# Decoder of two layers on eight cores: gates of the experts applied to the products' results, scores and masks in tiles, first loads and orders planned anew

## The diff under test

- **Experts.** `m_weighted`, `m_weighted_out`, the turning, storing and loading of the gate weights go. TensorE multiplies the ungated input with each expert's weights into a bank of its own (16 products of 2 chunks, as before 8 groups of 4); VectorE adds the bank, times the gate, to the sum (`m_gated`). The output projections come 2 experts a product of 512 columns, gated the same way into two sums (`m_out_gated`).
- **Scores.** The query is no longer split into even and odd heads; the keys are (`kk`). One product covers 256 columns on 32 rows, and four such products in turn take the four groups of 32 rows. The mask is written by 16 small products (32 rows by 32 columns of TensorE, only the key columns from 32n on).
- **Values.** `values_summed` runs in one piece, its four groups of 32 columns in turn, instead of two halves of two groups.
- **Loads.** The first weights (keys first) and a slice of the constants come ahead of the rest, in other order and queues.
- **Orders.** All tables and the idle products are new: C and M steps stand in other places, M0's experts among A1's second attention.

```diff
-                def scores(S, step, k, kt):
-                    pe.wait_ge(const_sb, 3)
-                    for pair in ((0, 1), (2, 3)):
-                        b = {}
-                        for g in pair:
-                            b[g] = opened(step, S.prob[k], g + 1, g)
-                            nc.tensor.matmul(b[g][:, :], ident_b[:, :], mask_b[:, :].unsqueeze(1).broadcast_to([P, 4, P]), start=True, stop=False,
-                                             skip_group_check=True)
-                        for c in range(KC):
-                            for par, q in enumerate((S.qe, S.qo)):
-                                for g in pair:
-                                    r = slice(32 * g, 32 * g + 32)
-                                    o = (2 * c + par) * P
-                                    last = c == KC - 1 and par == 1
-                                    mm = nc.tensor.matmul(b[g][:, o:o + P], q[r, c, :], kt(r, c), start=False, stop=last,
-                                                          tile_position=(32 * g, 0), skip_group_check=True)
...
+                def scores(S, step, k, kk):
+                    pe.wait_ge(const_sb, 2)
+                    b = [opened(step, S.prob[k], g + 1, g) for g in range(G)]
+                    for n in range(G):
+                        rows = slice(32 * n, 32 * n + 32)
+                        for g in range(G):
+                            r = slice(32 * g, 32 * g + 32)
+                            keys = b[g][rows, :].rearrange("p (h k) -> p h k", h=4)[:, :, 32 * n:P]
+                            nc.tensor.matmul(keys, ident4_b[r, :], mask4_b[r, 0:P - 32 * n].unsqueeze(1).broadcast_to([32, 4, P - 32 * n]),
+                                             start=True, stop=False, tile_position=(32 * g, 32 * n), skip_group_check=True)
+                    for c in range(KC):
+                        for g in range(G):
+                            r = slice(32 * g, 32 * g + 32)
+                            mm = nc.tensor.matmul(b[g][:, 2 * c * P:2 * (c + 1) * P], S.q[r, c, :], kk(r, c), start=False, stop=c == KC - 1,
+                                                  tile_position=(32 * g, 0), skip_group_check=True)
...
-                def values_summed(S, step, k, half, done, v):
-                    pe.wait_ge(S.probT_sb[k], nth(S.probT_sb[k], 2 * half + 2))
+                def values_summed(S, step, k, done, v):
+                    pe.wait_ge(S.probT_sb[k], nth(S.probT_sb[k], G))
...
-                            for g in (2 * half, 2 * half + 1):
+                            for g in range(G):
...
-                def m_experts(n):
-                    g, c = n // KC, n % KC
...
-                    pe.wait_ge(M.wx_sb, nth(M.wx_sb, n + 1))
-                    b = opened("M e.0", M.core_sb, 1) if n == 0 else bank("M e.0")
-                    for j in range(G):
-                        mm = nc.tensor.matmul(b[:, 0:3 * H0], M.wx[:, n % RING, j * P:(j + 1) * P], wmoe[:, g, c, j, :],
-                                              start=(n == 0 and j == 0), stop=(n == 2 * G - 1 and j == G - 1))
+                def m_experts(e):
+                    g, j = e // G, e % G
...
+                    pe.wait_ge(M.xT_sb, nth(M.xT_sb, 1))
+                    b = opened(f"M e.{e}", M.qkv_sb, e + 1)
+                    for c in range(KC):
+                        mm = nc.tensor.matmul(b[:, 0:3 * H0], M.xT[:, c, :], wmoe[:, g, c, j, :], start=(c == 0), stop=(c == KC - 1))
...
-                def m_out(g):
...
-                    for j in range(G):
-                        mm = nc.tensor.matmul(b[:, 0:D], M.wbc[:, g, j * P:(j + 1) * P], wmo[:, G * g + j, :],
-                                              start=(g == 0 and j == 0), stop=(g == G - 1 and j == G - 1))
+                def m_out(n):
...
+                    b = opened(f"M o.{n}", M.out_sb, 2 * n + 2)
+                    nc.tensor.matmul(b[:, :], M.aoT[:, :], wmo[:, 2 * n:2 * n + 2, :], start=True, stop=True).then_inc(M.mo_ps, 1)
...
+                def m_gated(e):
+                    dve.wait_ge(M.ex_ps, nth(M.ex_ps, e + 1))
+                    if e == 0:
+                        dve.wait_ge(M.w16_sb, nth(M.w16_sb, 1))
+                        v = nc.vector.tensor_scalar(M.qkv[:, :], bank("M e.0")[:, 0:3 * H0], M.w16[:, 0:1], None, ALU.mult)
+                    else:
+                        dve.wait_ge(M.qkv_sb, nth(M.qkv_sb, e))
+                        v = nc.vector.scalar_tensor_tensor(M.qkv[:, :], bank(f"M e.{e}")[:, 0:3 * H0], M.w16[:, e:e + 1], M.qkv[:, :], ALU.mult, ALU.add)
+                    v.then_inc(M.qkv_sb, 1)
+                def m_out_gated(n):
+                    dve.wait_ge(M.mo_ps, nth(M.mo_ps, n + 1))
+                    for q, sums in enumerate((M.x, M.odd)):
+                        e = 2 * n + q
+                        o = bank(f"M o.{n}")[:, q * D:(q + 1) * D]
...
+                            v = nc.vector.scalar_tensor_tensor(sums[:, :], o, M.w2[:, e:e + 1], sums[:, :], ALU.mult, ALU.add)
+                        v.then_inc(M.out_sb, 1)
```

More of the change, by code:

```diff
@@ L180, in at @@
         self.sm, self.one, self.m8, self.i8, self.i8f = b("sm"), b("one"), b("m8"), b("i8"), b("i8f")
-        self.wbc, self.wx, self.p, self.pT, self.aoT, self.qkv, self.qkT = (
-            b("wbc"), b("wx"), b("p"), b("pT"), b("aoT"), b("qkv"), b("qkT"))
-        self.w16, self.wT, self.gate, self.ss, self.ssc, self.rn = b("w16"), b("wT"), b("gate"), b("ss"), b("ssc"), b("rn")
+        self.ones, self.odd, self.p, self.pT, self.aoT, self.qkv, self.qkT = (
+            b("ones"), b("odd"), b("p"), b("pT"), b("aoT"), b("qkv"), b("qkT"))
+        self.w16, self.w2, self.ss, self.ssc, self.rn = b("w16"), b("w2"), b("ss"), b("ssc"), b("rn")
         self.cxT, self.vb, self.vm, self.kvb, self.kdb, self.fk, self.fq = (
@@ L350, in decoder @@
             rows = b["xT"].rearrange("p c n -> p (c n)")
-            B.keep(t, repT=b["qe"], oT=b["qo"], kT=b["xT"], rep=rows,
+            B.keep(t, repT=b["q"], oT=b["kk"], rep=rows,
                    fq=b["probs"][:, 2:4, :].rearrange("p b (j n) -> p (b j) n", j=2))
             take = rooms["m"][t]
-            M.keep(t, wbc=take(G, BANK), wx=take(RING, BANK), x=take(D), xT=take(KC, P), p=take(P), pT=take(P), aoT=take(P),
-                   qkv=take(3 * H0), qkT=take(KC, P), ss=sb(f"m{t}_ss", [P, 1]), ssc=sb(f"m{t}_ssc", [P, 1]), rn=sb(f"m{t}_rn", [P, 1]),
-                   gate=nc.dram_tensor(f"gate_weights{t}", (E0, P), F32, kind="Internal").ap())
+            M.keep(t, ones=take(P), odd=take(D), room=take(6 * BANK - P - D), x=take(D), xT=take(KC, P), p=take(P), pT=take(P), aoT=take(P),
+                   qkv=take(3 * H0), qkT=take(KC, P), ss=sb(f"m{t}_ss", [P, 1]), ssc=sb(f"m{t}_ssc", [P, 1]), rn=sb(f"m{t}_rn", [P, 1]))
             m = M.of_turn[t]
-            M.keep(t, w16=m["pT"][:, 0:E0], wT=m["p"][0:E0, :])
+            M.keep(t, w16=m["sm"][:, 3, :], w2=m["sm"][:, 4, :])
             c = f"c{t}"
@@ L372, in decoder @@
         bvT = M.qkT
-        ones = M.wbc[:, 0, 0:P]
+        ones = M.ones
         x_ld, c_ld, xT_ld, cT_ld = [[sem(f"{n}{t}_ld") for t in range(SEQS)] for n in ("x", "c", "xT", "cT")]
@@ L456, in _ @@
                 pe.wait_ge(const_sb, 1)
-                for _ in range(WARM_PRE):
-                    nc.tensor.matmul(ps[7][:, 0:P], ones, ones, start=True, stop=True)
+                for n in WARM_PRE:
+                    nc.tensor.matmul(ps[7][:, 0:n * P], ones, ones.unsqueeze(1).broadcast_to([P, n, P]), start=True, stop=True)
             @pre.scalar
             def _(act):
-                act.dma_start(attn0_sb[:, 0:KC * D], attn0[:, 0:KC * D]).then_inc(w_a0[0], 16)
-                act.dma_start(cst[:, :], const).then_inc(w_c, 16)
+                act.dma_start(attn0_sb[:, KC * D:2 * KC * D], attn0[:, KC * D:2 * KC * D]).then_inc(w_a0[1], 16)
         with nc.Block(no_gpsimd_drain=True) as block:
@@ L497, in a_last_weights @@
                     load(ffn_sb[:, :], ffn, w_f)
-                def m_weights_stored():
-                    sp.wait_ge(M.wT_sb, nth(M.wT_sb, 1))
-                    sp.dma_start(M.gate, M.wT).then_inc(M.w_st, 16)
-                def m_weights_spread():
-                    sp.wait_ge(M.w_st, nth(M.w_st, 16))
-                    if M.turn:
-                        for s in M.w_ld:
-                            sp.wait_ge(s, nth(s, 0))
-                    for g in range(G):
-                        load(M.wbc[:, g, :], M.gate[G * g:G * g + G, :].rearrange("e t -> (e t)").unsqueeze(0).broadcast_to([P, BANK]), M.w_ld[g])
                 def f_store():
@@ L550, in idle_products @@
                             pe.wait_ge(*taken[b.name])
+                        left, right = (ones, ones) if step in ("A q", "A k", "A v", "A sc0") else (ident, mask)
                         for _ in range(n):
-                            nc.tensor.matmul(b[:, 0:P], ident, mask, start=True, stop=True)
```

(112 more changed lines are left out.)

220 lines of the change are left out of this document (103 added, 117 removed).

## The computation

```python
# layer 0
x = ln(x + mha(x, causal, 16 heads of 16))             # w_qkv, b_qkv, w_out, b_out
x = ln(x + attention(x, ctx, ctx, causal))             # 16 heads, no weights
w = softmax of relu(l2norm(x) @ l2norm(sim) - sigmoid(gates)) over its experts   # (tokens, 16)
q, k, v = (sum_e w[:, e] * (x @ proj[e]) for proj in (q_proj, k_proj, v_proj))   # each 256 -> 128
ao = softmax(causal(q @ k.T / sqrt(128))) @ v
x = ln(x + sum_e (w[:, e] * ao) @ o_proj[e])           # each 128 -> 256
# layer 1
x = ln(x + gqa(x, causal, 16 heads, 4 of keys))        # Wq, Wk, Wv, Wo
x = ln(x + linear_attention(x, ctx))                   # relu features, 64 a head
x = ln(x + swiglu(x) with low-rank additions of 2 of 8 experts)
```

## Baseline

| | before |
|---|---|
| time, median of 3 runs | 210.87 us (208.59 to 210.89) |
| profiled execution, slowest core: time and span | 211.0 us (cores 204.6 to 211.0) |
| TensorE busy, share | 190.1 us, 90% |
| VectorE busy | 104.0 us, 49% |
| ScalarE busy | 80.2 us, 38% |
| GpSimd busy | 31.1 us, 15% |
| chain that ended last | TensorE 70%, ScalarE 11%, VectorE 7%, DMA 6%, issue 3%, GpSimd 2% |
| gate weights loaded back (DMA) | 8 loads of 256 KB, 5.4 to 6.4 us each to landing |

### One profiled run, no edit

One profiled execution on the slowest core, in us unless ns is written; L12 is line 12 of the kernel. 1 busy time (PEld: TensorE's weight loads), 2 busy tenths in 40 slices (PEclk: granted clock), 3 DMA queues, 4 the chain that ended last, 5 costly groups with the idle time before them and its releaser, 6 DMA issues.

```text
span 211.0 us, 3479 instructions; the slowest of 8 cores (204.6 to 211.0 us)
## 1 busy us (share of the span) xinstructions
PE 190.1 (90%) x1324; PEld 143.5 (68%) x1324; DVE 104.0 (49%) x268; ACT 80.2 (38%) x235; POOL 31.1 (15%) x49
## 2 busy tenths in 40 slices
PE   7799999899693999979999998998979999999981
PEld 6768776786582556545677656786759896598840
DVE  0367385667763126123622217553778253664463
ACT  2349297925940000011000129403266544282520
POOL 3200325012100100000000000031010061401651
PEclk9999999999999699999999999999997999999997
DMA  5999999940008894070000000000000000000001
GB/s 131 272 333 301 350 329 305 326 148 0 0 16 184 248 327 139 5 196 3 0 3 0 0 2 0 3 0 0 5 0 0 3 0 0 3 0 0 3 2 50
DMA packets 6464, 19.44 MB, mean 92 GB/s; under 512 B 528, under 2 KB 3888, under 8 KB 5680
## 3 DMA queue, kind: packets, MB, share of 16 engines
q1 hardware_dynamic: 6160, 18.64, 28.7%
q10 hardware_dynamic: 288, 0.58, 1.1%
HBM read 18.94 MB, written 0.28 MB: 91 GB/s over the span
## 4 chain that ended last, share of the span: by engine, by line
PE 70%; ACT 11%; DVE 7%; DMA 6%; issue 3%; POOL 2%; SPq 0%; ACTq 0%; DVEq 0%; POOLq 0%
PE ps L721 18%; PE ps L754 7%; PE ps L567 7%; PE ps L614 5%; PE ps L574 5%; PE ps L906 5%; PE ps L603 4%; PE ps L917 4%; DMA attn_sb<-in_attn 3%; ACT ffn_sb L1012 3%; PE ps L933 2%; DMA attn_room<-gate_weights 2%; PE ps L593 2%; ACT b_room L1012 2%; PE ps L557 2%
## 5 line engine op out<-in xcount | busy, mean ns | idle before, releaser
L721 PE MATMUL ps<-moe_sb,m_room 128*128 128x384 f32 x64 | 23.1, 518 | 3.5 <-issue 3.5
L721 PE MATMUL ps<-moe_sb,attn_room 128*128 128x384 f32 x64 | 21.8, 488 | 1.0 <-DVE attn_room L1380 1.0
L721 PEld LDWEIGHTS ps<-moe_sb,m_room 128*128 128x128 f32 x64 | 12.6, 202 | 12.2 <-issue 5.6
L721 PEld LDWEIGHTS ps<-moe_sb,attn_room 128*128 128x128 f32 x64 | 11.7, 190 | 8.1 <-DVE attn_room L1380 1.2
L1380 DVE TENSOR_TENSOR m_room<-m_room 128x512 f32<-128x512 f32 x8 | 5.4, 690 | 14.8 <-PE ps L721 11.3
L1012 ACT ACTIVATE attn_room<-ps,attn_room 128x128 f32<-128x128 f32 x32 | 9.3, 426 | 5.3 <-DVE attn_room L1263 5.3
L1021 ACT ACTIVATE attn_room<-ps 128x512 f32<-128x512 f32 x16 | 10.2, 647 | 2.8 <-PE ps L603 2.8
L1012 ACT ACTIVATE ffn_sb<-ps,ffn_sb 128x128 f32<-128x128 f32 x32 | 9.2, 394 | 4.8 <-DVE ffn_sb L1263 4.8
L1380 DVE TENSOR_TENSOR attn_room<-attn_room 128x512 f32<-128x512 f32 x8 | 5.4, 690 | 11.1 <-DMA attn_room<-gate_weights 5.9
L1004 ACT ACTIVATE b_room<-ps 128x256 f32<-128x256 f32 (+1 forms) x4 | 1.4, 359 | 20.3 <-PE ps L557 20.2
L1172 POOL TENSOR_TENSOR b_rstd<-b_ve,neg_half 128x1 f32<-128x1 f32 x4 | 2.6, 644 | 44.6 <-DVE b_ve L1253 44.6
(11 more groups left out here) (358 smaller groups left out, 416.8 us busy)
## 6 DMA issues: line engine op xcount, KB each, us to landing
moe_sb<-in_moe_qkv SPq DMA_DIRECT2D x4, 1536.0 KB, 20.8
ffn_sb<-in_ffn SPq DMA_DIRECT2D x1, 3656.0 KB, 14.2
wmo<-in_moe_o SPq DMA_DIRECT2D x1, 2048.0 KB, 34.5
cross_sb<-in_cross SPq DMA_DIRECT2D x1, 1410.0 KB, 10.1
m_room<-gate_weights SPq DMA_DIRECT2D x4, 256.0 KB, 6.4
attn_room<-gate_weights SPq DMA_DIRECT2D x4, 256.0 KB, 5.4
attn_sb<-in_attn SPq DMA_DIRECT2D x1, 704.0 KB, 35.5
attn_sb<-in_attn SPq DMA_DIRECT2D x2, 256.0 KB, 6.8
```

Of the source, the lines that this page charges most:

```text
L721: mm = nc.tensor.matmul(b[:, 0:3 * H0], M.wx[:, n % RING, j * P:(j + 1) * P], wmoe[:, g, c, j, :], start=(n == 0 and j == 0), stop=(n == 2 ...
```

## A guess before measuring

TensorE was taken to bound the kernel, busy 190.1 of 211.0 us. Scores and values 12.7, masks 1.9 and the hole 5.3 made 19.9 us off; with 6 expected back, the forecast was 197 us, range 189 to 206.

## Timing with the edit

The edit saved 13.0% of the run time.

The changed kernel takes 183.16 us (median of 4 runs, 182.44 to 184.10) against 210.88 us (4 runs, 208.59 to 211.10): the ratio is 0.870, with a 95% interval of 0.864 to 0.876.

What follows compares the result with a forecast made beforehand.

Steps and rivals of the forecast that it cites:

- a stretch at lower clock: First 16 expert instructions, before the change: 7.09 us where later ones take 5.26; its removal was counted within the 5.3 us.
- Scores, values and masks: Six attentions: scores 2.28 to about 1.1 us, values 2.00 to 1.08 (together 12.7 off); masks 0.87 to 0.55 (1.9 off).
- The hole ahead of the experts: Before the first expert, TensorE stood 3.5 us during the gate weights' load; removing this and the slow first instructions saves 5.3.
- I expect 6 to come back: In attentions and output banks: ScalarE's exponentials and copies, and VectorE's draining of each bank, return 6 us.
- The other side: In attentions: mask products do not overlap, VectorE's passes (up to 20 us net) delay TensorE; near 216 us, slower given 0.04.

## Review

### Why the prediction was right in direction and wrong in size

The forecast was 197 us: 19.9 us off TensorE's time and its one long hole, and 6 of them given back. It was 183.2. By the page of the slowest core TensorE's busy time fell by 20.5 us (190.1 to 169.6), where the forecast had 16.4 (14.6 for scores, values and masks and 1.8 for a stretch at lower clock). Its idle time fell by 8.2 us (20.9 to 12.7), where the forecast had it rise by 2.5 (3.5 off and 6 back). So most of the miss is in the waits.

**Which engine bounds.** TensorE, as forecast; it is busy 93% of the span after the change. VectorE took on 19 us of passes (104.0 to 123.4) without holding TensorE up by more than 0.3 us at a time in the experts.

**Scores, values and masks, forecast 14.6 us.** The mechanism was right: with four groups of rows or columns in turn, all scores of an attention take what half took with two in turn, 1.15 us. The Trainium skill states in "TensorEngine Tiling (Array Packing)", section Key Properties, that different tiles can run their weight loads and products in parallel. The trace agrees: the same 32 score instructions kept TensorE busy for 4.5 us with two groups in turn and for 2.3 with four. The size was about right too: with the turns and the small masks alone taken back the cores came out 10.9 us later. That kernel keeps the values in one piece, with which they took 9.3 us of busy time against 12.2 in the kernel before; the two together are some 13.8 us, an estimate. The groups' busy times (scores and values 26.3 to 13.4 us, masks 7.7 to 2.4) overlap those of their neighbours and must not be added up as time.

**The hole ahead of the experts, forecast 5.3 us.** With the gate weights' way through DRAM left out, and the gates with it, the kernel before gained only 1.3 to 2.4 us by core. The 3.5 us of standing and 1.8 us of lower clock were read from the slowest core; of the others one stood 2.8 us and had the lower clock too, and six stood 0.4 to 2.5 us at full clock. This term was too large.

**"I expect 6 to come back": the step that failed.** The reason given was that exponentials and copies on ScalarE pace the attentions once TensorE is quicker. With the steps in their old order that is true and worse than forecast: with the tiles (four groups in turn and small masks) alone put into the kernel before, everything came back. (The values then stand in one piece where their second half stood, and VectorE builds the small masks; how much of the waits is due to that stays open.) TensorE's waits for exponentials went from 6.2 to 13.4 us, its clock fell with them, and the best core of the profiled execution ended at 206.3 us against 204.6 to 206.1. The Trainium skill states in "TensorEngine Tiling (Array Packing)", section PSUM Bottleneck, that tiling speeds up TensorE but not the emptying of PSUM. The trace agrees: from 10 to 40 us VectorE and ScalarE did about the same work as before (19.7 and 18.7 us against 18.9 and 18.7), and TensorE did less (22.4 against 28.4). With the steps in their new order nothing came back: TensorE's idle time is 11.9 us with the tiles and 11.6 without. Expert products that need no gates stand between the turned probabilities, and the 6.2 us of waits for exponentials that the kernel before had went as well, which the forecast had left standing.

**The main cause** is that two things came together. The tiles shortened TensorE's work, and the new order of steps, with expert products that need no gates, kept the saving from coming back as waits and took out the old waits for exponentials. TensorE's time on one undisturbed, or least disturbed, core of each kernel (us; the second and third kernels have the values in one piece too):

| | busy | idle | span |
|---|---|---|---|
| kernel before | 188.0 | 17.9 | 205.9 |
| tiles alone | 177.5 | 29.3 | 206.8 |
| everything but the tiles | 178.4 | 11.6 | 190.0 |
| the whole change | 167.1 | 11.9 | 179.0 |

In the old order the busy time falls by 10.5 us with the tiles, and the time does not; in the new order the tiles are worth 10.9 us. Everything else is worth 15.6 us of the 26.5 by core (14.6 against the kernel before on the same chip). That is not filled waits alone: 6.3 us of it are idle time and 9.6 are busy time. Of the idle time the waits for exponentials were 6.2 us and the wait ahead of the first expert 1.5 on this core, and other waits grew by some 1.4. Of the busy time, values in one piece had some 2.9 us (12.2 to 9.3) and the turning of probabilities 1.5 (14.6 to 13.1). What makes up the other 5 us or so of busy time stays open; of all these parts only the way through DRAM was tried alone.

How much hangs on the filling shows where it was undone: with the tiles kept, putting eleven expert products back behind the attention cost 12 us, with one wait of 5.4 us that VectorE's order of steps opened and some 15 us at a granted clock of 0.50, the level of 1.2 GHz.

**The other side**, mask products that do not overlap and VectorE's passes in the attentions' way, did not happen: masks fell from 7.7 to 2.4 us of busy time, and no wait of TensorE for a gating pass was longer than 0.3 us.

### What to carry to other kernels

A saving on the engine that bounds is worth its time only where the engines it then waits for are covered: ask what will fill the new wait before adding up the saving. Work that loses a dependency (products that no longer wait for gates) can be worth more as filling than for the latency that it saves (here 12 us against 1.3 to 2.4), so price the places where it may now stand. Read a hole from several cores, and add up lengths on the chain, not busy times of groups that overlap.

### What the runs showed of the hardware

- With the eleven expert products put behind the attention, TensorE's granted clock stood at 0.50 (1.2 GHz) for three windows of 5 us around one wait of 5.4 us, and was back at 0.97 (2.4 GHz for most of the window) once the experts ran without a break, so the work around the hole took longer too. The fall was no answer to that wait: on core 4 the clock was at 0.50 from 43.3 us on, with TensorE busy 3.03 of 3.20 us there, and the wait began at 46.6.
- Sixteen mask products on tiles of 32 rows by 32 columns took 0.40 us of busy time an attention, where four full ones took 1.28 (2.4 and 7.7 us for six).
- Score products of the same shape have the same length each, 400 ns, whether two or four groups take turns; only the time between their starts shows that they run side by side.
